# Silu on ScalarE in the first expert layer, raw logits, a differently paced start and another order of steps, in a four-layer transformer kernel on 8 cores

### What is the reference?

```python
# x: (16, 256, 128) float32; four layers, each x = x + f(layernorm(x))
x = x + attn_a(layernorm(x))   # 16 heads of 8, q and k under an rms norm, softmax
x = x + ffn(layernorm(x))      # first expert layer
x = x + attn_b(layernorm(x))   # 16 heads of 8 with rope, differences of pairs of softmaxes, a head norm
x = x + ffn(layernorm(x))      # second expert layer, with the same weights

def ffn(xt):                   # xt: tokens x 128
    scores = softmax(xt @ gate_w.T)            # 8 experts
    top_scores, sel = top_k(scores, 2)
    for e in range(8):                         # for the tokens that chose e
        xe = xt * their_score
        out += (silu(xe @ w1[e]) * (xe @ w3[e])) @ w2[e]
    return out + (silu(xt @ w1s) * (xt @ w3s)) @ w2s   # the shared expert, for all tokens
```

### What was edited?

In layer F alone (`SILU = "F"`) ScalarE computes Silu, and VectorE's `raised` and `squares` steps fall away there; layer H keeps tanh. Two tiny activations, `to_silu` and `to_exp`, stand where ScalarE is to take the table of each function. In both expert layers `lg_keep` is gone: maxima and indices are taken from the unscaled logits in PSUM, and the scale goes into the exponential. For the second sequence in F the exponential is a power on GpSimd. At the start the warm matmuls ahead of the first step are 8, 1 after x has come, 1 after each of the two statistics steps, and 2 from `IDLE`, in place of 9, 3 and 4. The slots of `v` and of the first sequence's `k` are zeroed first on GpSimd. All of `PLAN`, `ROOM` and `IDLE` is new; `IDLE` sums to 46 in place of 50. The diff, cut:

```diff
+SILU = "F"
 PLAN = {
     "A": {
-        "fill_q": ((0.60,), (17.28,)),
-        "fill_k": ((8.44,), (14.71,)),
-        "fill_v": ((6.87,), (15.60,)),
+        "fill_q": ((0.60,), (14.77,)),
+        "fill_k": ((3.16,), (15.11,)),
+        "fill_v": ((0.03,), (1.60,)),
...
     "F": {
+        "to_silu": ((37.31,), ()),
-        "lg_keep": ((34.04,), (45.39,)),
-        "gate_exp": ((34.92,), (48.47,)),
+        "gate_exp": ((35.67,), ()),
+        "gate_pow": ((), (46.74,)),
...
     "B": {
+        "to_exp": ((67.10,), ()),
...
-WARM_START, WARM_NORM = 9, 3
+WARM_START = 8
...
 IDLE = {
-    ("x_turn", "A", 0, 0): 4, ("project", "A", 0, 0): 1, ("x_turn", "A", 1, 0): 2, ("project", "A", 1, 0): 4,
+    ("x_turn", "A", 0, 0): 2, ("project", "A", 0, 0): 3, ("project", "A", 0, 1): 1, ("x_turn", "A", 1, 0): 1,
...
                 keep_warm(first, WARM_START)
                 pe.wait_ge(x_loaded[0], 16)
-                keep_warm(first, WARM_NORM)
+                keep_warm(first, 1)
+                for n in range(2):
+                    pe.wait_ge(*mv_sb.upto("A", 0, n + 1))
+                    keep_warm(first, 1)
...
                 def gate_exp(layer, s, i):
                     act.wait_ge(*shift_sb.upto(layer, s))
-                    act.activation(power[s][:], shifted[s][:], ACT.Exp).then_inc(pow_sb.of(s), 1)
+                    act.wait_ge(*rstd_sb.upto(layer, s, 1))
+                    for c in range(CHUNKS):
+                        ins = act.activation(power[s][:, c, :], shifted[s][:, c, :], ACT.Exp, scale=rstd[s][:, c:c + 1])
+                    ins.then_inc(pow_sb.of(s), 1)
...
+                def silu(layer, s, e):
+                    act.wait_ge(*h_mm.upto(layer, s, e + 1))
...
+                    for c in range(CHUNKS):
+                        ins = act.activation(to[:, c, :], of[:, c, :], ACT.Silu, scale=gate_of[s][:, c, e:e + 1])
+                    ins.then_inc(th_sb.of(s), 1)
+
+                def to_exp(layer, s, i):
+                    act.activation(tiny[:, 61:62], rms_eps[:], ACT.Exp)
+
+                def to_silu(layer, s, i):
+                    act.activation(tiny[:, 62:63], rms_eps[:], ACT.Silu)
...
+                def gate_pow(layer, s, i):
+                    pool.wait_ge(*shift_sb.upto(layer, s))
+                    pool.tensor_tensor(power[s][:], base_e[:].rearrange("p (c e) -> p c e", e=E), shifted[s][:], ALU.pow
+                                       ).then_inc(pow_sb.of(s), 1)
...
-                def lg_keep(layer, s, i):
-                    dve.wait_ge(*lg_mm.upto(layer, s))
...
+                    if layer in SILU and s == 1:
+                        dve.wait_ge(*rstd_sb.upto(layer, s, 1))
+                        for c in range(CHUNKS):
+                            ins = dve.tensor_scalar(shifted[s][:, c, :], logits_of(layer, s)[:, c, :], top[s][:, c, 0:1],
+                                                    rstd[s][:, c:c + 1], ALU.subtract, ALU.mult)
+                        ins.then_inc(shift_sb.of(s), 1)
+                        return
...
+                    to, z = slot_of(hid, s, e), parts_of(layer, s, e)[:, 1]
+                    if layer in SILU:
+                        dve.wait_ge(*th_sb.upto(layer, s, e + 1))
+                        for c in range(CHUNKS):
+                            ins = dve.scalar_tensor_tensor(to[:, c, :], z[:, c, :], gate_of[s][:, c, e:e + 1],
+                                                           slot_of(th, s, e)[:, c, :], ALU.mult, ALU.mult)
+                        ins.then_inc(hid_sb.of(s), 1)
+                        return
                     dve.wait_ge(*u_sb.upto(layer, s, e + 1))
```

More of the change, by code:

```diff
@@ new lines @@
+        "lam_exp": ((20.59,), ()),
+        "lam": ((21.27,), ()),
+        "square": ((9.48, 9.80), (13.68, 14.01)),
+        "sums": ((10.16, 10.48), (14.13, 14.45)),
+        "root": ((10.62, 10.92), (15.29, 15.48)),
+        "over": ((10.96, 11.24), (16.22, 17.57)),
+        "rms": ((11.50, 11.83), (17.83, 18.17)),
+        "q_scale": ((9.82,), (17.08,)),
+        "fill_v": ((0.03,), (1.60,)),
+        "split": ((12.17, 13.57), (19.74, 20.92)),
+        "lo": ((12.68, 14.08), (20.24, 21.62)),
@@ new lines @@
+        "v_keep": ((14.75,), (21.27,)),
+        "bias": ((23.53,), (24.20,)),
+        "w_high": ((18.50,), (22.30,)),
+        "wo_scale": ((79.59,), ()),
+        "w_low": ((24.86,), (27.46,)),
+        "k_turn": ((13.66, 14.03), (22.33, 26.95)),
+        "kt_keep": ((14.33, 14.81), (24.27, 28.15)),
+        "q_turn": ((14.95, 15.32), (23.14, 26.58)),
+        "qt_keep": ((15.63, 16.48), (23.72, 27.28)),
+        "scores": ((16.43, 18.22, 20.00, 21.81), (25.52, 28.06, 30.13, 31.96)),
+        "exps": ((16.97, 17.87, 18.78, 19.68, 20.65, 21.55, 22.46, 23.36),
+                   (26.05, 26.95, 28.62, 29.53, 30.66, 31.56, 33.00, 33.90)),
@@ L100 @@
+        "values": ((19.00, 20.81, 23.60, 24.52), (29.13, 30.65, 33.01, 35.19)),
+        "ot_keep": ((20.11, 21.92, 24.71, 25.62), (30.24, 31.76, 35.54, 36.30)),
+        "o_turn": ((22.70, 26.14), (32.49, 36.90)),
+        "over_sums": ((23.53, 26.78), (33.13, 37.54)),
+        "tokens": ((24.32, 27.07), (33.42, 37.83)),
+        "a_turn": ((27.46,), (38.97,)),
+        "at_keep": ((27.88,), (39.39,)),
+        "out_project": ((28.59,), (39.89,)),
+        "residual": ((29.24,), (40.54,)),
     },
@@ L140 @@
-        "residual": ((50.29,), (64.86,)),
+        "to_silu": ((37.31,), ()),
+        "stats": ((29.69,), (40.99,)),
+        "aggregate": ((30.57,), (42.45,)),
+        "guard": ((31.26,), (43.56,)),
+        "rstd": ((31.49,), (43.79,)),
+        "norm": ((30.87,), (43.16,)),
+        "x_turn": ((31.65,), (43.75,)),
+        "xt_keep": ((32.47,), (44.17,)),
+        "high": ((32.73,), (44.43,)),
+        "low": ((33.26,), (44.96,)),
+        "logits": ((34.02,), (44.89,)),
+        "tops": ((34.63,), (45.50,)),
@@ new lines @@
+        "shifted": ((35.40,), (46.31,)),
+        "index": ((35.03,), (47.09,)),
+        "gate_exp": ((35.67,), ()),
+        "gate_pow": ((), (46.74,)),
+        "picks": ((36.21,), (47.54,)),
+        "masks": ((36.70,), (49.96,)),
+        "chosen": ((36.99,), (50.24,)),
+        "total": ((36.14,), (49.89,)),
+        "share": ((36.63,), (50.12,)),
+        "share_rstd": ((36.87,), (50.77,)),
+        "weights": ((37.19,), (50.84,)),
+        "gates": ((37.39,), (51.04,)),
+        "up": ((34.39, 36.19, 37.34, 38.04, 39.19, 41.00, 42.60, 43.97, 45.72),
+                   (46.64, 50.46, 51.16, 51.87, 52.80, 55.01, 56.17, 57.09, 58.45)),
@@ L183 @@
-        "out_project": ((91.66,), (107.37,)),
-        "residual": ((92.31,), (108.02,)),
+        "to_exp": ((67.10,), ()),
+        "stats": ((51.13,), (65.40,)),
+        "aggregate": ((51.66,), (65.93,)),
+        "guard": ((52.87,), (67.76,)),
+        "rstd": ((53.10,), (67.99,)),
+        "norm": ((51.96,), (66.23,)),
+        "x_turn": ((52.58,), (66.82,)),
+        "xt_keep": ((53.00,), (67.24,)),
+        "project": ((53.50, 54.15), (67.72, 69.52)),
+        "qkv_keep_b": ((54.35, 55.00), (68.73, 70.36)),
@@ new lines @@
+        "rope": ((55.96, 56.64), (71.09, 72.47)),
+        "rope_sin": ((55.61, 57.32), (71.77, 75.33)),
+        "rope_sum": ((57.67, 58.00), (74.54, 76.36)),
+        "split": ((58.34, 58.68), (74.99, 76.81)),
+        "lo": ((59.03, 59.70), (75.68, 77.32)),
+        "v_keep": ((72.12,), (90.51,)),
+        "k_turn": ((60.05, 64.75), (76.64, 79.59)),
+        "kt_keep": ((60.63, 65.33), (77.70, 80.33)),
+        "q_turn": ((60.64, 67.03), (78.19, 79.22)),
+        "qt_keep_b": ((61.22, 67.61), (79.38, 79.85)),
@@ L185 @@
+        "mean": ((82.87, 87.87), (101.23, 104.54)),
+        "head_root": ((83.42, 88.43), (101.78, 105.09)),
+        "head": ((87.80, 90.15), (104.46, 106.82)),
+        "a_turn": ((90.89,), (107.36,)),
+        "at_keep": ((91.30,), (107.78,)),
+        "out_project": ((91.98,), (108.27,)),
+        "residual": ((92.62,), (108.92,)),
     },
     "H": {
[L187 to L190, removed]
@@ new lines @@
+        "aggregate": ((93.61,), (109.90,)),
+        "guard": ((94.30,), (110.59,)),
+        "rstd": ((94.53,), (110.82,)),
+        "norm": ((93.91,), (110.20,)),
+        "x_turn": ((94.49,), (110.79,)),
+        "xt_keep": ((95.17,), (111.21,)),
+        "high": ((94.90,), (111.48,)),
+        "low": ((95.77,), (112.06,)),
+        "logits": ((96.32,), (112.12,)),
+        "tops": ((96.93,), (112.74,)),
+        "shifted": ((97.33,), (113.51,)),
+        "index": ((98.14,), (113.14,)),
+        "gate_exp": ((97.60,), (113.77,)),
@@ new lines @@
+        "picks": ((98.59,), (113.65,)),
+        "masks": ((98.78,), (113.84,)),
+        "chosen": ((99.11,), (114.41,)),
+        "total": ((98.07,), (114.34,)),
+        "share": ((99.19,), (114.53,)),
+        "share_rstd": ((99.50,), (114.71,)),
+        "weights": ((99.41,), (114.61,)),
+        "gates": ((99.68,), (114.90,)),
+        "squares": ((100.10,), (115.50,)),
```

(44 more changed lines are left out.)

236 lines of the change are left out of this document (69 added, 167 removed), and 117 rows, old and new, of tables (IDLE, ROOM).

### What does the profiler show before the change?

How to read it: one execution, slowest core, us unless ns; L and a number is a source line. 1 busy time by engine, 2 the same in 40 slices (tenths; PEclk the granted TensorE clock), 3 DMA queues, 4 the chain that set the end, 5 groups by cost and what they waited for, 6 DMA issues and landing times.

```text
span 131.4 us, 3323 instructions; the slowest of 8 cores (130.8 to 131.4 us)
## 1 busy us (share of the span) xinstructions
PE 120.5 (92%) x1126; PEld 90.0 (68%) x1126; DVE 105.2 (80%) x357; ACT 86.5 (66%) x200; POOL 45.1 (34%) x72
## 2 busy tenths in 40 slices
PE   6997979999999999999999699797899999999991
PEld 2344634665589999999964356343546899999990
DVE  3489999864589997899899993897837999979941
ACT  4014599979828954787616799813999595659750
POOL 1362696990500130255020243347133681500000
PEclk9999999999999999999999999999999999999999
DMA  3769910000000000000000000000000000001001
GB/s 105 162 192 247 276 68 5 0 0 5 0 0 7 0 0 2 0 5 0 0 0 5 0 2 0 5 0 0 0 5 5 0 5 0 0 0 44 3 0 40
DMA packets 1968, 3.91 MB, mean 30 GB/s; under 512 B 160, under 2 KB 1184, under 8 KB 1952
## 3 DMA queue, kind: packets, MB, share of 16 engines
q1 hardware_dynamic: 1664, 3.09, 8.4%
q10 hardware_dynamic: 288, 0.61, 2.1%
HBM read 3.44 MB, written 0.26 MB: 28 GB/s over the span
## 4 chain that ended last, share of the span: by engine, by line
PE 70%; DVE 10%; ACT 9%; issue 6%; POOL 2%; DVEq 0%; POOLq 0%; ACTq 0%
PE psum L678 11%; PE psum L512 9%; PE psum L606 8%; PE psum L658 7%; PE psum L660 6%; PE psum L659 6%; PE psum L668 6%; DVE qs L992 5%; ACT probs L752 5%; PE psum L593 3%; PE psum L537 3%; PE psum L543 2%; PE psum L617 2%; PE psum L636 2%; PE psum L573 2%
## 5 line engine op out<-in xcount | busy, mean ns | idle before, releaser
L752 ACT ACTIVATE probs<-psum 128x1024 f32<-128x1024 f32 x32 | 31.0, 1036 | 4.3 <-PE psum L593 4.2
L773 ACT ACTIVATE probs<-psum,half_gates 128x128 f32<-128x128 f32 x72 | 22.0, 369 | 10.8 <-PE psum L660 8.2
L512 PE MATMUL psum<-warm 128*128 128x512 bf16 x62 | 20.1, 431 | 4.0 <-DVE warm L895 1.2
L658 PE MATMUL psum<-w_hi,x_hi 128*128 128x256 f32 x72 | 22.5, 313 | 0.0
L1171 DVE SCALAR_TENSOR_TENSOR probs<-probs,half_squares,psum 128x128 f32<-128x128 f32 x72 | 21.0, 340 | 0.4
L992 DVE TENSOR_REDUCE qs<-psum 128x4 fp32r<-128x1024 f32 x16 | 19.0, 1220 | 1.9 <-PE psum L573 1.8
L678 PE MATMUL psum<-w,probs 128*128 128x128 f32 x144 | 20.2, 277 | 0.0
L815 POOL TENSOR_TENSOR rstd<-vare,minus_half 128x2 f32<-128x2 f32 x8 | 5.7, 718 | 42.1 <-DVE vare L924 42.1
L660 PE MATMUL psum<-w_hi,x_lo 128*128 128x256 f32 x72 | 20.1, 280 | 0.0
L659 PE MATMUL psum<-w_lo,x_hi 128*128 128x256 f32 x72 | 20.1, 279 | 0.0
L678 PEld LDWEIGHTS psum<-w,probs 128*128 128x128 f32 x144 | 18.0, 191 | 0.1
(11 more groups left out here) (119 smaller groups left out, 204.7 us busy)
## 6 DMA issues: line engine op xcount, KB each, us to landing
w<-in_w SPq DMA_DIRECT2D x3, 576.0 KB, 6.4
late<-in_late SPq DMA_DIRECT2D x1, 776.0 KB, 8.9
small<-in_small ACTq DMA_DIRECT2D x1, 344.0 KB, 5.6
front<-in_front ACTq DMA_DIRECT2D x1, 256.0 KB, 3.4
x<-in_x SPq DMA_DIRECT2D x2, 128.0 KB, 4.5
out<-x SPq DMA_DIRECT2D x2, 128.0 KB, 2.3
```

Of the source, the lines that this page charges most:

```text
L512: pe.matmul(banks(step)[:, 0:512], warm[:, 0:P], warm[:], start=True, stop=True)
L658: pe.matmul(to_c, x_hi_c, hi, start=True, stop=False)
L752: act.activation(probs[s][:, 2 * (g % 4):2 * (g % 4) + 2, :, :].rearrange("p j c s -> p (j c s)"), banks(("scores", layer, s, g // 2), g % ...
L773: ins = act.activation(to[:, c, :], of[:, c, :], ACT.Tanh, scale=half_gates[s][:, c, e:e + 1])
```

### How long did it take before?

| | before |
|---|---|
| time, median of 3 runs | 133.5 us (133.37 to 133.69) |
| the profiled execution, time | 133.17 us |
| its span, slowest core (all cores) | 131.4 us (130.8 to 131.4) |
| TensorE matmul busy | 120.5 us (92%), 1126 matmuls |
| of that, warm matmuls | 20.1 us, 62 matmuls |
| VectorE busy | 105.2 us (80%) |
| ScalarE busy | 86.5 us (66%) |
| GpSimd busy | 45.1 us (34%) |
| granted TensorE clock | 1.00 of full speed in all slices |
| chain that ended last | TensorE 70%, VectorE 10%, ScalarE 9%, issue 6%, GpSimd 2% |

### Did it help?

Slower: a run takes 0.94% more time than it did.

The changed kernel is slower, by 0.9%: 134.69 us (134.50 to 135.37) against 133.58 us (133.37 to 133.69) for the kernel before, measured beside it, a ratio of 1.0094 with a 95% interval of 1.0057 to 1.0132.

What follows compares the result with a forecast made beforehand. The prediction took TensorE to bound the expert layers and expected the gain mainly from the start: 133.5 - 0.6 (start) - 0.1 (Silu) = 132.8 us, with a range of 131.8 to 134.0 us.

Steps and rivals of the forecast that it cites:

- The new order in attention B could go either way, and I count it as zero.: Attention B: the changed order of steps might help or hurt, so it entered the sum as 0 us.
- The expert layers are bound by TensorE, and the work taken off VectorE is worth 0.1 us.: Layer F: TensorE stays full, so 7.4 us off VectorE gains only 0.1 us, through an earlier next attention.
- The start gives 0.6 us.: First turn of x: three fewer warm matmuls ahead gain up to 1.2 us, 0.6 us after deductions.
- the 0.4 and 0.2 us that were taken off again: Start: deductions of 0.4 us for new waits between warm matmuls and 0.2 us for three ahead of the projection.
- Two more table loads cost nothing.: ScalarE: two extra loads of 1.28 us each, charged nothing as it has 2.39 to 3.51 us work in 5.
- The strongest way to a slower kernel: Layer F, second sequence: GpSimd power of about 3 us starves TensorE over a microsecond, 134.3 us; any slowdown over 0.2%: 0.23.

### Why was the prediction wrong?

The prediction was 132.8 us, a gain of 0.6 at the start and of 0.1 from Silu; the kernel takes 134.69 us, 0.9% more than before.

**The main cause.** The kernel is slower because the new order of steps and the new functions each cost more than the new start gives. On a core at full clock (the median span of such cores) the kernel went from 131.2 to 132.4 us. The new start alone took 130.6 us, 0.6 less than before; the new functions with the old tables took 132.0 us, 0.8 more. If the parts add, which no run shows, the new order has the remaining 1.0 us (132.4 - 132.0 + 0.6), the largest part.

Where the order loses it is shown: the last scores of the second sequence in attention B began 0.93 us further behind than its first ones, where with the new functions in the old tables that stretch lost 0.01 us and with the new start alone nothing; its last output turn came 1.07 us later than before (at 104.04 in place of 102.97 us). That the end follows this point is shown too. In ten changed kernels that turn lay between 0.78 us earlier and 2.05 us later than before and the end between 0.76 us earlier and 2.29 us later; and where the first sequence's first down product came 0.8 us sooner but this attention did not, the end did not move (+1.33 in place of +1.28 us). Behind it TensorE is full, 8.00 of 8 us in 112 to 120 and in 120 to 128 us, and nothing is caught up.

What makes up the 0.93 us is shown in part. Between the sixth and the seventh of that sequence's eight exponentials ScalarE now has a copy and the gate's exponential, 0.75 us from the one to the other, where before there was no gap. The last scores, for their part, wait for the sixth exponential, because the new table gives them the PSUM banks 2 and 3 that it reads. With the gate's exponential and the up products both moved away, TensorE still stood idle for 0.65 us ahead of these scores and ScalarE then for 0.38 us behind them, so moving the gate's exponential alone couldn't help. How much the banks alone cost was not run; from the traces it is at most 0.2 us as the kernel stands, and at most some 0.5 us with the gate's exponential moved too, both estimates. The rest of the 0.93 us is open.

**"The new order in attention B could go either way, and I count it as zero."** This is the step that failed: a term put at nothing without a reason, which came to about +1.0 us by the sum above. Two things on paper pointed at it. The trace of the kernel before has the last three exponentials back to back in 2.90 us, so each one's scores were ready while another ran; the new `ROOM` gives the last scores the banks of the exponential before, and the new `PLAN` puts the gate's exponential ahead of the seventh.

**The expert layers are bound by TensorE, and the work taken off VectorE is worth 0.1 us.** The first half held: VectorE's busy time fell by 8.1 us and TensorE was as full as before, 5.00 of 5 us in 45 to 50 and in 50 to 55 us. A Silu costs ScalarE what a tanh costs (370 and 371 ns). The term itself failed, in size and in sign: the new functions with the old tables took 0.8 us more on a core at full clock in place of 0.1 less. In the time of the slowest core this is not clear of the noise (134.41 against 133.85 us, ratio 1.0033, 0.9987 to 1.0078). About 0.2 us of it is the first turn of x in B, whose input VectorE makes behind the gate's steps, and 0.1 to 0.2 us comes at the last values of the second sequence in B; some 0.2 us lies at the start, where single profiled executions differ by as much; the rest is open.

**The start gives 0.6 us.** The size came out: with the new start alone a core took 130.6 us in place of 131.2 us, and in the profiled execution every later step came about 0.78 us sooner, to the end. That is in part luck. The wait of 1.57 us ahead of the first turn of x, from which the term started, was the longest of eight cores (0.22 to 1.57 us), no row gave the 0.4 and 0.2 us that were taken off again, and the run kept one warm matmul ahead of the projection, not three. In the changed kernel the first exponential has only 0.30 us of the gain (0.28 to 0.49 us in the eight kernels with the new order), and the first maxima of B 0.05 us. One new step on the way is a zeroing of 0.91 us on VectorE (the second sequence's `q` slots), ahead of the copy of q that the first scores need:

```profile
15.57 0.91 DVE L943 MEMSET qs<- 128x1024 f32 x1 [0.16 <-issue]
```

What it costs there was not run. By the first maxima of B the new functions alone, in the old order, were 0.56 us behind, so a part of the loss up to there can be theirs and not the order's. And even alone the gain did not reach the measured time (133.95 against 133.85 us, ratio 0.9993, 0.9958 to 1.0028): in the profiled execution the slowest of the eight cores was one with a stretch at half the clock.

**Two more table loads cost nothing.** No cost is seen. Here the timeline of the changed kernel on ScalarE, ahead of attention B:

```profile
67.68 1.28 ACT L799 ACT_TABLE_LOAD   x1
68.97 0.20 ACT L799 ACTIVATE tiny<-rms_eps 128x1 f32<-128x1 f32 x1
69.10 0.38 ACT L710 ACTIVATE xt<-psum 128x256 f32<-128x256 f32 x1
```

The load fills 1.28 us between a copy and the next. The difference to the kernel before is the same on both sides of it: -0.05 us at the first maxima of B (63.5 us), -0.03 us at the turn of x in the second sequence (68.29 against 68.31 us), and -0.23 us at the first exponential of B. Around the other load, ahead of Silu, the new functions with the old tables were 0.25 us behind at the turn of x before it and 0.28 us at the one after it. The Trainium skill ("ScalarE: Activation LUTs", what a table load costs) gives 1,283 ns for the load and a further 1,380 ns for a drain; the first is what this trace shows, while the next activation here begins 0.01 us after the load, so the second was not paid behind it.

**The strongest way to a slower kernel was to be the power on GpSimd.** It took 2.92 us, as estimated (about 3 us), and was not it. With the new functions in the old tables, power included, ScalarE waited 1.84 us for the gates, but TensorE was idle for 0.04 us in all, as the profile has it, up to the next turn of x in B, which came 0.2 us later, not over a microsecond. This rival's time of 134.3 us, itself above the range's end of 134.0 us, is near the measured 134.69 us by other causes, which is luck.

### What carries over to other kernels?

- When a table of buffers changes, look first at the busiest chain of a producer and a consumer, here scores and exponentials: rows that run back to back say that the next input lies ready. Two things can end that, a buffer that the next input shares with what is being read, and a step of another chain put between; where both come, to take away one shows nothing, as the other fills its place. A count of matmuls or of instructions doesn't show it.
- A new order is a term of the sum like any other, and so are functions that change several engines' steps; find the point after which one engine is full to the end, and ask when it is reached in either order. Gains off that path (here 0.8 us at a down product) come back as a wait.
- A fix of one wait in an in-order stream moves all that stands behind it: seven kernels here, each with a visible wait or filler of the changed one removed or eased, gained nothing.

### What did the runs show of the hardware?

- Single cores fell to half the clock (1.2 of 2.4 GHz) for about 3.4 us, others of the same execution not: 0.67 in a window of 5 us, core mean 0.987, and about 1.6 us more span. TensorE had been busy for 3.78 of the 5 us ahead of it, and on a core of the same execution that kept its clock for 3.74 of 5. In the kernel before 37 of 456 core records show one, with the new start alone 23 of 80. A metric of the slowest core can so hide a gain of 0.6 us that most cores have.
- A power of 128x16 on GpSimd took 2.92 us and one of 128x8 1.65 us; an exponential of 128x16 on ScalarE took 0.26 us, or 0.52 us for two of 128x8 with a scale of their own.
